# Attention scores from four 32-row tiles in full fp32, 512 queries at a time in one four-bank PSUM buffer, instead of 96-row products of copied, split operands

**Profile.** How to read it: one execution, slowest core, us unless ns; L and a number is a source line. 1 busy time by engine, 2 the same in 40 slices (tenths; PEclk the granted TensorE clock), 3 DMA queues, 4 the chain that set the end, 5 groups by cost and what they waited for, 6 DMA issues and landing times. The chain is left out here.

```text
span 1744.7 us, 28151 instructions
## 1 busy us (share of the span) xinstructions
PE 1387.7 (80%) x10301; PEld 924.0 (53%) x10301; DVE 1100.3 (63%) x2231; ACT 876.7 (50%) x1281; POOL 555.1 (32%) x1142
## 2 busy tenths in 40 slices
PE   5679898989898988899889988998889986303554
PEld 3445555555555555556556655665566654202443
DVE  3327776667665765676557655865576874585653
ACT  2246575656555655665556655665666763001111
POOL 1403421352125212520352035203530412007775
PEclk7789999999989998999899989998999987556777
DMA  2052017000800071006200620053004401103332
GB/s 66 25 112 58 2 34 184 26 1 25 188 31 2 25 168 51 2 26 152 67 2 26 138 80 2 25 123 96 2 2 110 109 2 54 52 0 97 103 105 82
DMA packets 73201, 107.04 MB, mean 61 GB/s; under 512 B 12385, under 2 KB 56418, under 8 KB 73058
## 3 DMA queue, kind: packets, MB, share of 16 engines
q1 hardware_dynamic: 65872, 88.37, 20.2%
q0 software_dynamic: 6144, 16.79, 3.0%
q10 hardware_dynamic: 1042, 0.01, 0.0%
HBM read 20.98 MB, written 25.43 MB: 27 GB/s over the span
## 5 line engine op out<-in xcount | busy, mean ns | idle before, releaser
L901 ACT ACTIVATE probs<-scores 128x1024 f32<-128x1024 f32 x512 | 514.6, 1023 | 260.0 <-PE scores L677 159.3
L1148 DVE TENSOR_TENSOR prob_sum<-prob_sum,probs 128x512 f32<-128x512 f32 x640 | 443.2, 745 | 0.0
L677 PE MATMUL scores<-query_stack,key_stack 96*128 96x256 f32 x2048 | 345.1, 309 | 38.9 <-ACT probs L901 35.7
L677 PEld LDWEIGHTS scores<-query_stack,key_stack 96*128 96x128 f32 x2048 | 281.3, 198 | 115.5 <-ACT probs L901 71.5
L697 PE MATMUL acc<-probs,v_sb 128*32 128x256 f32 x4096 | 301.1, 402 | 0.7 <-ACT probs L901 0.7
L934 POOL TENSOR_TENSOR attn_T<-acc_sb 128x256 f32<-128x256 f32 x64 | 66.4, 1037 | 455.2 <-DVE acc_sb L1133 445.0
L719 PE MATMUL shared<-w_sb,chan 128*128 128x512 f32 (+1 forms) x512 | 188.0, 504 | 5.0 <-DVE chan L1057 5.0
L697 PEld LDWEIGHTS acc<-probs,v_sb 128*32 128x32 f32 x4096 | 117.6, 113 | 114.1 <-issue 39.1
L1441 ACT ACTIVATE zT<-zT_ps 128x256 f32<-128x256 f32 x64 | 24.6, 384 | 230.2 <-PE zT_ps L1263 230.2
L1148 DVE TENSOR_TENSOR prob_sum<-probs 128x512 f32<-128x512 f32 x128 | 87.1, 721 | 80.3 <-PE acc L707 71.2
L719 PE MATMUL shared<-chan,w1T 128*128 128x512 f32 x256 | 127.4, 623 | 5.6 <-DVE lo L1105 3.6
(11 more groups left out here) (162 smaller groups left out, 2006.4 us busy)
## 6 DMA issues: line engine op xcount, KB each, us to landing
query_stack<-hi SPq DMA_DIRECT2D x128, 128.0 KB, 2.5
key_stack<-hi SPq DMA_DIRECT2D x128, 128.0 KB, 2.5
x_sb<-in_x_dram SPq DMA_DIRECT2D x8, 1024.0 KB, 5.4
key_stack<-lo SPq DMA_DIRECT2D x64, 128.0 KB, 2.5
query_stack<-lo SPq DMA_DIRECT2D x64, 128.0 KB, 2.5
v_sb<-v_next SPq DMA_DIRECT2D x16, 512.0 KB, 3.7
out_dram<-resid SPq DMA_DIRECT2D x16, 512.0 KB, 4.3
tokens_scratch<-resid SPq DMA_DIRECT2D x16, 512.0 KB, 5.3
```

Source lines behind the costliest of these rows:

```text
L677: last = pe.matmul(score_ps[u % 2][:, QB * r:QB * (r + 1)], key_stack[stack, HG * g + r, P * kt:P * (kt + 1)], query_stack[stack, HG * g + ...
L901: act.activation(probs[:, u % PROBS, :], score_ps[u % 2][:, :], ACT.Exp, scale=DH ** -0.5) \
L1148: dve.tensor_tensor(total[:, part], probs[:, (u - 1) % PROBS, part] if kt == 1 else total[:, part], probs[:, u % PROBS, part], ALU.add).th ...
```

**Old kernel.**

| what | value |
|---|---|
| time, median of 3 runs | 1748.35 us (1747.0 to 1749.47) |
| profiled execution | 1746.61 us, its span 1744.7 us |
| mean granted TensorE clock | 0.889 of full speed |
| TensorE matmul busy (PE) | 1387.7 us, 80% |
| VectorE busy (DVE) | 1100.3 us, 63% |
| ScalarE busy (ACT) | 876.7 us, 50% |
| GpSimd busy (POOL) | 555.1 us, 32% |

**Computes.**

```python
x = x + _L0_conv_ref(_gn(x), ...)          # linear attention, "front"
t = _to_tokens(x)
t = t + _L1_attn_ref(_ln_t(t), w_qkv, w_agg, b_agg)
t = t + _L1_ffn_ref(_ln_t(t), gate_weight, experts)

def _L1_attn_ref(z, w_qkv, w_agg, b_agg):
    qkv = jnp.einsum('bnd,ed->bne', z, w_qkv).reshape(bs, N, 3, H, Dh)
    ...
    scores = jnp.einsum('bhnd,bhmd->bhnm', q, k) / sqrt(Dh)
    attn = jax.nn.softmax(scores, axis=-1)
    sa = jnp.einsum('bhnm,bhmd->bhnd', attn, v)
    sa = sa.transpose(0, 2, 1, 3).reshape(bs, N, H * Dh)
    out = jnp.einsum('bnd,ed->bne', sa, w_agg) + b_agg
```

**Change tried.** A unit becomes 4 heads, 128 keys and 512 queries, and a slot holds one unit. Queries and keys stay where the projection puts them (head r of a group in partitions 32r to 32r + 31), and the four heads' scores are four fp32 matmuls with 32 contraction rows, each in its own row tile of the array and its own PSUM bank. The stacks, the split into hi and lo on VectorE and the copies by DMA go; queries, keys and values have two buffers by image instead. The scores have one buffer of four banks, so the scores of a unit wait for the exponential of the one before. The exponentials are 128 x 2048, of which two are kept. The softmax's sums go to a bank of the two shared ones by a new step `total`. `EARLY` returns 0, so all steps of a slot come behind the weighing.

```diff
-QB = 256
+QB = 512
+HALF = QB // 2
 NQB = N // QB
 BLOCK_UNITS = T
 UNITS = G * NQB * BLOCK_UNITS
-PAIRS = UNITS // 2
-BLOCK_PAIRS = BLOCK_UNITS // 2
 SINKHORN_ITERS = 8
 LN_EPS = 1e-5
 CLIP = 1e-6
 PICKED = 3
-PROBS = 4
-DIRECT = 1
-MAX_ROW = 3 * DH
+PROBS = 2
+SUMMED = T - 2
...
-    key_stack = sb("key_stack", [P, H, N], F32R)
-    query_stack = sb("query_stack", [P, H, N], F32R)
-    hi = sb("hi", [P, 4, N])
-    lo = sb("lo", [P, 4, N])
-    v_sb = sb("v_sb", [P, T, C])
-    v_next = sb("v_next", [P, T, C])
+    qk = sb("qk", [P, 2, 4, N])
+    qk0 = sb("qk0", [P, T, 2 * C])
+    values = sb("values", [P, 2, T, C])
...
-    acc_sb = sb("acc_sb", [P, BANK])
+    acc_sb = sb("acc_sb", [P, QB])
+    sum_sb = sb("sum_sb", [P, QB])
...
-    score_ps = [ctx.enter_context(nc.psum_tensor(f"scores{i}", [P, HG * QB], F32)) for i in range(2)]
+    score_ps = ctx.enter_context(nc.psum_tensor("scores", [P, HG * QB], F32))
...
-def copy_group(sp, env, g):
-
-    hi, lo, query_stack, key_stack, s = (env[k] for k in ("hi", "lo", "query_stack", "key_stack", "sems"))
-    for r in range(HG):
-        h, src = HG * g + r, slice(DH * r, DH * (r + 1))
-        for quarter, q_part, k_part in ((0, hi, hi), (1, hi, lo), (2, lo, hi)):
-            dst = slice(DH * quarter, DH * (quarter + 1))
-            sp.dma_start(query_stack[dst, h, :].bitcast(F32), q_part[src, 2 * g, :]) \
-              .then_inc(s[f"group_copied{g}"], 16)
-            sp.dma_start(key_stack[dst, h, :].bitcast(F32), k_part[src, 2 * g + 1, :]) \
-              .then_inc(s[f"group_copied{g}"], 16)
-
-
-STACK_DMAS = 6 * HG * 16
...
-        dealt = (PAIRS if seg.has("front") else PAIRS // 2) if seg.has("attend") else 1
-        dealt = spread(steps, dealt) + [[]] * (PAIRS - dealt if seg.has("attend") else 0)
-        for k, slot in enumerate(dealt):
-            plan.append(Slot(PAIRS * attends + k if seg.has("attend") else None, [(seg, x) for x in slot]))
+        dealt = (UNITS if seg.has("front") else UNITS // 2) if seg.has("attend") else 1
+        dealt = spread(steps, dealt) + [[]] * (UNITS - dealt if seg.has("attend") else 0)
+        for u, slot in enumerate(dealt):
+            first, second = slot[:EARLY(slot)], slot[EARLY(slot):]
+            if seg.has("attend") and u % T == T - 1:
+                second = [("total", u // T), *second]
+            plan.append(Slot(UNITS * attends + u if seg.has("attend") else None,
+                             [(seg, x) for x in first], [(seg, x) for x in second]))
...
-                if u % UNITS == 0:
-                    await_count(pe, "group_copied0", STACK_DMAS * (a + segments[0].has("front")) if all_fronts else 0)
-                if u % UNITS == UNITS // 2:
-                    pe.wait_ge(s["group_copied1"], STACK_DMAS * (a + 1))
-                if u >= 2:
-                    pe.wait_ge(s["exp_done"], u - 1)
+                if u % (UNITS // 2) == 0 and a in fronts:
+                    for h in range(2):
+                        for j in (2 * g, 2 * g + 1):
+                            await_read(pe, fronts[a], "proj", j, h)
+                if u:
+                    pe.wait_ge(s["exp_done"], u)
                 for r in range(HG):
-                    last = pe.matmul(score_ps[u % 2][:, QB * r:QB * (r + 1)],
-                                     key_stack[stack, HG * g + r, P * kt:P * (kt + 1)],
-                                     query_stack[stack, HG * g + r, QB * qb:QB * (qb + 1)], start=True, stop=True)
+                    dims, place = slice(DH * r, DH * (r + 1)), (DH * r, 0)
+                    out, queries = score_ps[:, QB * r:QB * (r + 1)], slice(QB * qb, QB * (qb + 1))
+                    last = pe.matmul(out, qk[dims, a % 2, 2 * g + 1, P * kt:P * (kt + 1)],
+                                     qk[dims, a % 2, 2 * g, queries], start=True, stop=not shifted_by_max,
+                                     tile_position=place)
+                    if shifted_by_max:
+                        last = pe.matmul(out, ones[DH * r:DH * r + 1, :], top_scores[DH * r:DH * r + 1, g, queries],
+                                         start=False, stop=True, tile_position=place)
                 last.then_inc(s["scores_ready"], 1)
...
             def weigh(u):
                 a, g, blk, kt = u // UNITS, u % UNITS // (NQB * T), u // T, u % T
-                if u % UNITS == 0:
-                    await_count(pe, "v_copied0", 16 * (a + segments[0].has("front")) if all_fronts else 0)
-                if u % UNITS == UNITS // 2:
-                    pe.wait_ge(s["v_copied1"], 16 * (a + 1))
+                if u % UNITS == 0 and a in fronts:
+                    for k in range(T // 2):
+                        await_read(pe, fronts[a], "v", k)
                 if kt == 0 and blk >= 2:
                     pe.wait_ge(s["acc_copied"], blk - 1)
                 pe.wait_ge(s["exp_done"], u + 1)
-                acc, p = acc_ps[blk % 2], probs[:, u % PROBS, :]
-                for r in range(HG if kt > added else 0):
-
-                    pe.matmul(acc[DH * r:DH * (r + 1), QB:2 * QB], ones[:, 0:DH], p[:, QB * r:QB * (r + 1)],
-                              start=False, stop=False, skip_group_check=True, tile_position=(0, DH * r))
                 for r in range(HG):
-                    last = pe.matmul(acc[DH * r:DH * (r + 1), 0:QB],
-                                     v_sb[:, kt, P * g + DH * r:P * g + DH * (r + 1)],
-                                     p[:, QB * r:QB * (r + 1)], start=kt == 0, stop=kt == T - 1,
-                                     skip_group_check=True, tile_position=(0, DH * r))
+                    last = pe.matmul(acc_ps[blk % 2][DH * r:DH * (r + 1), :],
+                                     values[:, a % 2, kt, P * g + DH * r:P * g + DH * (r + 1)],
+                                     probs[:, u % PROBS, QB * r:QB * (r + 1)], start=kt == 0, stop=kt == T - 1,
+                                     tile_position=(0, DH * r))
                 last.then_inc(s["weighed"], 1)
-
-            def total(blk):
-
-                pe.wait_ge(s["summed"], 2 * added * (blk + 1))
-                for r in range(HG):
-                    last = pe.matmul(acc_ps[blk % 2][DH * r:DH * (r + 1), QB:2 * QB], ones[:, 0:DH],
-                                     prob_sum[:, QB * r:QB * (r + 1)], start=False, stop=True,
-                                     skip_group_check=True, tile_position=(0, DH * r))
-                last.then_inc(s["blocks_done"], 1)
...
-                if kind == "agg":
-                    pe.wait_ge(s["attn_ready"], G * NQB * seg.stores + NQB * (G - 1) + at[0] // (QB // P) + 1)
+                if kind == "total":
+                    blk = G * NQB * seg.attends + at[0]
+                    pe.wait_ge(s["summed"], 2 * SUMMED * (blk + 1))
+                    for r in range(HG):
+                        part, place = slice(QB * r, QB * (r + 1)), (0, DH * r)
+                        out = ps[DH * r:DH * (r + 1), :]
+                        pe.matmul(out, ones[:, 0:DH], prob_sum[:, part], start=True, stop=False, tile_position=place)
+                        last = pe.matmul(out, ones[:, 0:DH], probs[:, (T * blk + T - 1) % PROBS, part],
+                                         start=False, stop=True, tile_position=place)
+                elif kind == "agg":
...
+            if units and plan[0].unit == 0:
+                scores(0)
             for n, slot in enumerate(plan):
-                k = slot.pair
-                if k == 0:
+                u = slot.unit
+                if u is not None and u + 1 < units:
+                    scores(u + 1)
+                for st in slot.first:
+                    step(*st)
+                if u is not None:
+                    weigh(u)
+                for st in slot.second:
+                    step(*st)
+                if u is None and n + 1 < len(plan) and plan[n + 1].unit == 0:
                     scores(0)
-                    scores(1)
-                if k is not None:
-                    for u in (2 * k + 2, 2 * k + 3) if k + 1 < pairs else ():
-                        scores(u)
-                elif units and n and plan[n - 1].pair == pairs - 1:
-                    total(units // T - 1)
-                first, second = slot.halves
-                for st in first:
-                    step(*st)
-                if k is not None:
-                    if k and k % BLOCK_PAIRS == 0:
-                        total(k // BLOCK_PAIRS - 1)
-                    weigh(2 * k)
-                    weigh(2 * k + 1)
-                for st in second:
-                    step(*st)
...
+                if kind == "total":
+                    blk = G * NQB * seg.attends + at[0]
+                    ps = await_full(act, seg, *st)
+                    await_count(act, "attn_ready", 2 * blk)
+                    read(act.activation(sum_sb[:, :], ps[:, :], ACT.Copy), seg, *st)
```

(186 more changed lines are left out.)

73 lines of the change are left out of this document (24 added, 49 removed).

**Outcome.** New time over old: 1.0649, so slower.

| | median | lowest to highest |
|---|---|---|
| before, 8 runs beside it | 1747.91 us | 1746.82 to 1750.82 |
| after, 8 runs | 1861.82 us | 1858.43 to 1863.94 |

The ratio is 1.0649, with a 95% interval of 1.0637 to 1.0661. The forecast was 1770 us, 22 us slower, with a range up to 1860 us. The direction held, the size was off by a factor of five, and the time lies above the range.

What follows compares the result with a forecast made beforehand. The prediction took TensorE's queue to bound the kernel where the change acts. A loss of 99 us in empty slots less 77 us of gains (72 in full slots, 5 at start-up) gave 22 us slower, 1770 us, range 1690 to 1860.

Steps and rivals of the forecast that it cites:

- Scores and exponential take turns: Slots without steps: one score buffer prevents overlap, 3.25 us against about 2.4 in 117 slots, 99 us lost.
- The work of the products: Per slot: scores in four row tiles estimated at 1.1 us, the wide exponential at 1.9 us.
- The fear that row tiles overlap badly: Scores of a slot: row tiles overlap badly, 1.5 us per slot, the upper end of 1860 us.
- The gain in the slots with steps: 139 full slots: cheaper scores and weighing, smaller copy stalls and no split save some 72 us.
- the split on VectorE that no longer delays a bank: Full slots: the split on VectorE, which delays the release of a bank, goes and saves 44 us.
- The 5 us for a start without stack copies: Start-up: without stack copies it saves 5 us more.
- The other side: Full slots held up by bank releases behind the split: loss 50, gain 110, 1690 us; chance of over 0.2% faster 0.33.

**Why the prediction was right in direction and wrong in size.**

**The main cause was not in the sum.** The change keeps two exponentials of a 512-query unit where the kernel before kept four of 256 queries. The first addition of a block reads the first two, so the third exponential can't start before VectorE has done it, and VectorE does it behind the steps of the slot before and a reciprocal. ScalarE's exponentials waited 145.0 us for the sums. With four buffers put into the changed kernel and nothing else, these waits fell to 7.6 us and the time from 1861.8 to 1789.4 us: 71 of the 114 us, by the differences to the kernel before that ran beside each. Not all of it is waiting as such. TensorE's time at the lower clock, 1.2 GHz, in the attention fell as well, from 157 to 102 us, and how much of the 71 us that is worth was not measured. And the 71 us are an upper bound for what halving the number of buffers cost, since the kernel before waited 94.2 us for these sums: four large buffers put two slots between the first addition and the exponential that overwrites its operands, where the kernel before has one and the changed kernel none. This is the step that failed: the sum has no term for the smaller number of exponential buffers, and so prices it at nothing. The prediction never asked which instruction frees a buffer and where that one stands in its engine's queue. The bytes kept are the same; what shrank is the distance in slots between an addition and the exponential that waits for it.

**Scores and exponential take turns: right mechanism, wrong count and wrong base.** The prediction said that one score buffer keeps the scores of a slot and its exponential from overlapping, that an empty slot would take 3.25 us against 2.4, and that 117 slots are empty, 99 us lost.
- The 3.25 us was close: where nothing else waits, exponentials in slots without steps follow each other after 3.14 us in the changed kernel (718.47 to 721.61 us), with scores of 1.14 us and an exponential of 1.88 us. The two handoffs took 0.12 us, where the prediction supposed 0.25. On average these slots took 3.90 us, as waits for the sums fall into them too, and 3.18 with four exponential buffers.
- The 117 was wrong. It took the listed rests for slots without a step. Dealt out, 59 of the 256 slots have no step of the old list, and 15 of these get the new total step, so 44 have none at all. 68 have none on TensorE.
- The 2.4 us was read from one short stretch at the end of an image. Over the 44 slots the kernel before takes 3.07 us on average, from 2.14 up to over 4 us, as some of its pairs wait for VectorE's sums too.
- By these numbers the term is some 5 us (44 times 3.18 less 3.07, the 3.18 from the changed kernel with four exponential buffers). Holding the scores of the kernel before back in the same manner brought these slots to 3.31 us, some 10 us in sum, and cost 19 us in all (1765.2 against 1746.2 us), as slots with steps lose a little too.

**The work of the products was read rightly.** The prediction gave 1.1 us for the scores of a slot in four row tiles and 1.9 us for the wide exponential. The profile has 1.14 and 1.88 us. The four row tiles do run side by side: two fp32 products of 128 rows and 512 columns, in a step at 724.23 us of the changed kernel, take 1.98 us, so four would take 3.96, which is 3.5 times 1.14. The Trainium skill, TensorE: Matmul & The Clock Gate, section "Measured speedup vs the span model", states 3.07 times for four row tiles of 32 rows and 512 columns; here the measured ratio is somewhat better. The fear that row tiles overlap badly, at 1.5 us, fell. For the exponential the Trainium skill, ScalarE: Activation LUTs, section "What ACT_TABLE_LOAD costs", gives 186 ns and 0.833 ns per element. By that page the estimate is 1892 ns, and the trace agrees with its 1878. TensorE's busy time for scores and weighing fell by 56 us in all (from 345.1 and 301.1 to 308.3 and 282.1 us).

**The gain in the slots with steps did not come.** The prediction put 72 us there: 28 for cheaper products and 44 for the split on VectorE that no longer delays a bank. With the kernel before changed only so that the split no longer delays the bank's release, the time fell by 21 us (1727.3 against 1747.9 us), half of the term. What leaving the subtraction out altogether is worth beyond that, no run shows at the clock of the kernel before. And the 188 slots with steps on TensorE as a whole got longer: in the changed kernel with four exponential buffers they take 6.23 us on average against 5.91 before. A small part of that is the turns (5.99 in the kernel before with its scores held back). Where the steps stand is not the reason, since moving half of them ahead of the weighing made it 14 us slower (1803.6 against 1789.4 us).

The 5 us for a start without stack copies came: the first exponential begins at 116.8 us, against 121.5 to 125.1 in the traces of the kernel before and of its variants.

**The other side** that the prediction named, 1690 us, supposed that waits for a bank release behind the split hold the slots with steps up, and that the change would gain 110 us by their end. Taking the split off the release gave 21 us.

**What stays open.** With four buffers the changed kernel is still 43 us slower than before, and should have the 21 us of the earlier release on its side, so some 64 us are to be accounted for. The clock is not the reason: TensorE's time at 1.2 GHz in the attention is 102 us, against 146 in the kernel before. Taking turns explains 19 of the 64 us by the kernel before. Exponentials in halves, which let the next scores in earlier, brought 7 us, and the intervals of the two runs overlap. The rest lies in slots with steps. The new total step, which takes two rounds of four matmuls on TensorE at the head of its slot, was not run alone. In the timelines the 31 slots that hold it, up to the last block, take 23 us more than in the kernel before, and the slots behind them 10 us less, so it can be a part but hardly all.

**What to carry to other kernels.**

When units get larger and buffers fewer, list for each buffer the instruction that frees it and what stands before that instruction in its engine's queue. The same bytes in half as many, twice as large pieces removed the slack at each block's start and cost up to 71 us, more than the 56 us of TensorE's time that cheaper products saved. And a term "n slots times a difference" needs both n from the real deal of work and the base from an average over those slots, not from one short stretch.

**What was not expected of the hardware.**

Fewer rows in a matmul went with a lower clock. With the scores' contraction cut from 96 to 32 rows and the split left out, the kernel before went from 1747.3 to 1815.8 us. The score instruction took about as long (a mean of 309 ns both times), but the mean granted clock of the execution fell from 0.889 to 0.849, between 110 and 1400 us from 0.95 to 0.89. Between the first scores and the last weighing, the time at the lower level, 1.2 GHz, was 310 us instead of 146. The weighing, which was not touched, went from 301.1 to 324.8 us. A lower busy share is not the reason. In the stretches of 110 to 1400 us that ran at the full clock, matmuls were busy 932 of 1003 us (93%), against 1033 of 1154 us (90%) in the kernel before. Ahead of one fall, at 1079.3 us, they were busy 16.5 of 17.5 us, mostly with scores and weighing. The Trainium skill, TensorE: Matmul & The Clock Gate, section "What's actually happening", states that the gate follows how busy the engine has recently been; here a run with a higher busy share had the lower clock. That the rows are the cause is likely but not shown alone, as the same run left out VectorE's subtraction and released the bank earlier. With only the release earlier, all 96 rows and a subtraction of the same length, the clock was 0.891. Four 32-row tiles side by side, as in the changed kernel, did not show it: the changed kernel's clock was 0.894.
